# A recommendation tower: pairwise products moved in units, the last block gathered in halves, the dense features written among the pairs

## The diff under test

Gram matrices are made in seven parts: the two blocks of unit 0 in two quadrants each, 32 samples per quadrant over both banks; units 1 and 2 whole, 32 samples in each of four quadrants; then block 6 (16 samples in each of four quadrants) and the two halves of block 7 (16 samples in each of two quadrants). ScalarE's moves and VectorE's predicated copies go in two turns, each with two of the four quadrants of `pairs`; a tile's second move waits until VectorE has chosen in its first. There are 80 moves in place of 128, of which 48 are 32x128 and 32 are 32x64. The ids of block 7 are arranged so that its gathers bring samples 0 to 31 first and 32 to 63 after; its sets have 3, 2, 3 and 1 gathers. The 16 dense features are written into 16 rows of `pairs` that were unused (their weights into the same rows of the first layer's matrix) by four predicated copies on VectorE (one of them in two pieces), and the fifth product of each first-layer tile, with the work that prepared its operands, goes. Copies of the turned sets are divided otherwise between ScalarE and VectorE. The low parts of nine tables are made in two subtractions of 128x512 each.

```diff
+LAST_SETS = ((0, 1, 2), (3, 4), (5, 6, 7), (8,))
...
+for j in range(2, DUOS - 1):
+    at = {}
+    for n, i in enumerate(range(DUO_AT[j + 1], DUO_AT[j + 2])):
+        at[3 + 2 * n] = [(i, FIRST_CHUNKS)]
+        at[4 + 2 * n] = [(i, REST)]
+    LOWS.append(at)
...
+WHOLE, LOWER, UPPER = range(NQ), range(NQ // 2), range(NQ // 2, NQ)
+LARGE, SMALL = 32, 16
+PARTS = [tiles(0, LOWER, 0, LARGE), tiles(BLOCK, UPPER, 0, LARGE), tiles(UNIT, WHOLE, 0, LARGE),
+         tiles(2 * UNIT, WHOLE, 0, LARGE), tiles(3 * UNIT, WHOLE, 0, SMALL),
+         tiles(LAST_BLOCK * BLOCK, LOWER, SMALL, SMALL), tiles(LAST_BLOCK * BLOCK + HALF_BLOCK, UPPER, SMALL, SMALL)]
+PART_SETS = [2, 5, 11, 17, 20, 22, 24]
+PARTS_BEFORE = [0, 0, 2, 3, 4, 4, 4]
...
+SCALAR_SETS = (*range(N_EARLY), 11, 12, 13, 14, 15, 22)
...
+            def choose(p):
+
+                part = PARTS[p]
+                for turn in range(2):
+                    for i, tile in enumerate(part):
+
+                        dve.wait_ge(tile_moved, 2 * tiles_before(p) + turn * len(part) + i + 1)
+                        for q in half_turn(turn):
+                            src, dst = rows_and_places(tile, q, 0)
+                            mask = masks_sb[q * QUAD:(q + 1) * QUAD, 0, :].rearrange("p (c o) -> p c o", o=1)
+                            last = nc.vector.copy_predicated(dst, mask.broadcast_to([QUAD, CHUNKS, tile[3]]), src)
+                        if turn == 0:
+                            last.then_inc(tile_chosen, 1)
+                last.then_inc(chosen, 1)
...
+                return nc.vector.copy_predicated(pairs[:, :, samples], mask.broadcast_to([P, CHUNKS, n]),
+                                                 dense_sb[:, :, samples])
...
-            copy_sets(6)
+            copy_sets(23, 24)
             choose(5)
+            insert_dense(5, LAST_BLOCK * BLOCK - BLOCK, BLOCK + HALF_BLOCK)
             choose(6)
-            copy_sets(7)
-            choose(7)
+            insert_dense(6, LAST_BLOCK * BLOCK + HALF_BLOCK, HALF_BLOCK).then_inc(pairs_ready, 1)
...
+            def move(p):
+
+                act.wait_ge(gram_ready, p + 1)
+                for turn in range(2):
+                    for i, tile in enumerate(PARTS[p]):
+                        if turn:
+
+                            act.wait_ge(tile_chosen, tiles_before(p) + i + 1)
+                        for q in half_turn(turn):
+                            src, dst = rows_and_places(tile, q, HALF)
+                            last = nc.scalar.copy(dst, src)
+                        last.then_inc(tile_moved, 1)
...
+            copy_sets(22)
+            copy_middle(nc.scalar.copy, 22).then_inc(middle_copied, 1)
+            result(1)
+            hidden1(2)
             move(5)
-            hidden2(1)
+            hidden2(2)
             move(6)
...
-                    last = nc.tensor.matmul(sums[m], w1_dense_parts[:, columns], dense_parts[:, samples],
-                                            start=False, stop=True, skip_group_check=True)
...
-            layer1(2, unit_h1_ps)
-            transpose_block(7)
-            gram_block(7)
+            layer1(2, unit_h1_ps, range(M1 - 1))
+            transpose_sets(22)
+            layer1(2, unit_h1_ps, range(M1 - 1, M1))
+            transpose_sets(23)
+            gram_part(5)
+            transpose_sets(24)
             layer2(2)
+            pe.wait_ge(middle_copied, 1)
+            gram_part(6)
+            layer3(2)
             keep_busy(FILL, unit_h1_ps[0])
-            layer3(2)
             layer1(last_unit, last_h1_ps, tile_done=last_h1_done)
```

More of the change, by code:

```diff
@@ L42 @@
 SETS = GATHERS // SET
+BLOCKS = 8
+LAST_BLOCK = BLOCKS - 1
+BY_THREE = tuple(tuple(range(n * SET, (n + 1) * SET)) for n in range(SETS))
+LAST_SETS = ((0, 1, 2), (3, 4), (5, 6, 7), (8,))
+SETS_OF = [BY_THREE] * LAST_BLOCK + [LAST_SETS]
+MIDDLE = GATHERS // 2
+HALF_BLOCK = BLOCK // 2
+PER_LAST = P // HALF_BLOCK
 ROW_BLOCKS = 4
@@ L60, with tiles, tiles_before, block_of @@
 N_EARLY = 6
-LOWS = [{3: (0,)}, {3: (1, 2), 5: (3,), 6: (4,)}]
-LOWS += [{3: range(DUO_AT[j + 1], DUO_AT[j + 1] + 1), 6: range(DUO_AT[j + 1] + 1, DUO_AT[j + 2])}
-         for j in range(2, DUOS - 1)] + [{}]
+ALL = slice(0, HOT_CHUNKS)
+FIRST_CHUNKS, REST = slice(0, HOT_CHUNKS // 2), slice(HOT_CHUNKS // 2, HOT_CHUNKS)
+LOWS = [{3: [(0, ALL)]}, {3: [(1, ALL), (2, ALL)], 5: [(3, ALL)], 6: [(4, ALL)]}]
+for j in range(2, DUOS - 1):
[4 more added lines that the diff above has]
+    LOWS.append(at)
+LOWS.append({})
 HIGHS_FIRST = [ONE_HOTS, ONE_HOTS] + [0] * (DUOS - 2)
 assert SETS * SET == GATHERS and SET * P <= BANK
+def tiles(first, quadrants, at, n):
+    return [(first + i * n, s, at, n) for i, s in enumerate(quadrants)]
+WHOLE, LOWER, UPPER = range(NQ), range(NQ // 2), range(NQ // 2, NQ)
[5 more added lines that the diff above has]
+PARTS_BEFORE = [0, 0, 2, 3, 4, 4, 4]
+def tiles_before(p):
+    return sum(len(part) for part in PARTS[:p])
 def duo_of(i):
     return sum(at <= i for at in DUO_AT[1:])
+def block_of(z):
+    return min(z // SETS, LAST_BLOCK)
+def gathers_of(z):
+    u = block_of(z)
+    return SETS_OF[u][z - u * SETS]
+SCALAR_SETS = (*range(N_EARLY), 11, 12, 13, 14, 15, 22)
 def by_scalar(z):
-    return z < N_EARLY or z % SETS == 1
+    return z in SCALAR_SETS
 def scalar_copies(z):
@@ L85, in vector_copies, with build_tower @@
     return z + 1 - scalar_copies(z)
-def build_tower(nc, table, ids_firsts, hot_tables, hot_ids, row_numbers, dense_spread, w1, behind, w2,
+def build_tower(nc, table, ids_firsts, hot_tables, hot_ids, row_numbers, dense, w1, masks, w2,
                 biases_w3, out):
@@ L153, in build_tower @@
         hot_ps = [hidden_ps, gram_ps]
-        gram = [gram_ps[:, i, :].rearrange("p (g f) -> p g f", f=FEATS) for i in range(2)]
+        gram = gram_ps[:].rearrange("p b (g f) -> p (b g) f", f=FEATS)
         h1_ps = hidden_ps[:, 0, :].rearrange("p (m s) -> p m s", s=UNIT)
@@ L196, in build_tower @@
         gathered = [sem(f"gathered{i}") for i in range(ROW_BLOCKS * SETS)]
+        last_gathered = [sem(f"last_gathered{i}") for i in range(len(LAST_SETS))]
         transposed = sem("transposed")
@@ L199, in build_tower @@
         copied_vector = sem("copied_vector")
+        middle_copied = sem("middle_copied")
         gram_ready = sem("gram_ready")
         tile_moved = sem("tile_moved")
+        tile_chosen = sem("tile_chosen")
+        chosen = sem("chosen")
         pairs_ready = sem("pairs_ready")
@@ L247, in next_tables, with load_dense @@
                     load_table(i)
[L249 to L258, removed]
+            def load_dense():
+                sp.wait_ge(dense_cleared, 1)
+                for c in range(CHUNKS):
+                    first = c * NQ
+                    sp.dma_start(dense_sb[first:first + (NQ - 1) * (QUAD + 1) + 1:QUAD + 1, c, :],
+                                 dense[first:first + NQ, :]).then_inc(dense_in, 16)
             load_ids(0)
@@ L294, in _ @@
                     for k in range(n * SET, (n + 1) * SET):
+                        if u < LAST_BLOCK:
+                            landed = gathered[place * SETS + n]
+                        else:
+                            landed = last_gathered[sum(k > last[-1] for last in LAST_SETS)]
                         pool.indirect_dma_start(
@@ L297, in _ @@
                             bass.IndirectOffsetOnAxis(row_idx[:, u * GATHERS + k:u * GATHERS + k + 1].bitcast(U32), 0),
-                        ).then_inc(gathered[place * SETS + n], 16)
+                        ).then_inc(landed, 16)
         def place(copy, j):
@@ L306, in place_last, with copy_columns @@
             return copy(emb_t[:, half * half_batch:(half + 1) * half_batch, HOT - 1], last_sums[half])
+        def copy_columns(copy, z, first_column, n, feature, first_sample, samples):
+            src = turned[z % TURNED][:].rearrange("p f s -> p (f s)")[:, first_column:first_column + n * samples]
+            return copy(emb_t[:, first_sample:first_sample + samples, feature:feature + n].rearrange("p s f -> p f s"),
+                        src.rearrange("p (f s) -> p f s", s=samples))
         def copy_set(copy, z):
-            u, n = divmod(z, SETS)
@@ new lines, in copy_set @@
+            k = gathers_of(z)[0]
+            if u < LAST_BLOCK:
+                return copy_columns(copy, z, 0, SET * PER_GATHER, HOT + k * PER_GATHER, u * BLOCK, BLOCK)
+            if MIDDLE in gathers_of(z):
+                return copy_columns(copy, z, 0, COLD - k * PER_LAST, HOT + k * PER_LAST, u * BLOCK, HALF_BLOCK)
+            half = k > MIDDLE
+            k -= half * (MIDDLE + 1)
+            return copy_columns(copy, z, 0, len(gathers_of(z)) * PER_LAST, HOT + k * PER_LAST,
+                                u * BLOCK + half * HALF_BLOCK, HALF_BLOCK)
@@ new lines, in copy_middle, with rows_and_places @@
+        def copy_middle(copy, z):
+            n = COLD - MIDDLE * PER_LAST
```

(112 more changed lines are left out.)

108 lines of the change are left out of this document (43 added, 65 removed).

## The computation

```python
# batch 512, 32 features, embeddings of 128 floats, float32 throughout
e = jnp.stack([tbl_f[ids[:, f]] for f in range(32)], axis=1)   # [512, 32, 128]
dot = jnp.einsum('bnd,bmd->bnm', e, e)                         # Gram matrix of each sample
iu, ju = jnp.triu_indices(32, k=1)
z = dot[:, iu, ju]                                             # [512, 496]
h = jnp.concatenate([z, dense_ctx], axis=1)                    # [512, 512], 16 dense columns
h = jnp.maximum(h @ W_top1 + b_top1, 0.0)                      # 512 -> 512
h = jnp.maximum(h @ W_top2 + b_top2, 0.0)                      # 512 -> 256
y = h @ W_top3                                                 # 256 -> 1
```

## The kernel as it stood

| | |
|---|---|
| median of 3 runs | 122.58 us (122.03 to 124.28) |
| profiled execution, its own time | 122.14 us |
| span of the profile | 120.3 us |
| PE, VectorE, ScalarE, GpSimd busy | 92%, 75%, 73%, 64% |
| granted TensorE clock | full in every slice (1.00) |
| 128x1024 subtraction for a low part (L341) | 14 times, mean 1217 ns |
| 128x1024 comparison for one-hots (L334) | 56 of all forms, mean 684 ns |
| VectorE busy from 20 to 30 us, from 30 to 40 us | 10.00 us, 9.85 us |

### Its profile

One profiled execution on the slowest core, in us unless ns is written; L12 is line 12 of the kernel. 1 busy time (PEld: TensorE's weight loads), 2 busy tenths in 40 slices (PEclk: granted clock), 3 DMA queues, 4 the chain that ended last, 5 costly groups with the idle time before them and its releaser, 6 DMA issues.

```text
span 120.3 us, 3894 instructions
## 1 busy us (share of the span) xinstructions
PE 110.7 (92%) x1612; PEld 93.5 (78%) x1612; DVE 90.7 (75%) x216; ACT 87.5 (73%) x210; POOL 77.0 (64%) x78
## 2 busy tenths in 40 slices
PE   4999898999999999999999699999999979797992
PEld 4977455778888888888888599989797849695990
DVE  3549979999999979979534999976999389729001
ACT  4088992994969979889495899568986598367322
POOL 2787878777777777777767777776777765000000
PEclk9999999999999999999999999999999999999999
DMA  2999886959869596695112222121221212000000
GB/s 60 360 402 391 297 275 194 391 192 281 345 157 397 124 353 160 213 397 141 44 44 70 50 53 61 49 64 50 60 57 49 68 49 70 1 5 0 0 5 1
DMA packets 8036, 17.98 MB, mean 149 GB/s; under 512 B 3153, under 2 KB 3921, under 8 KB 7890
## 3 DMA queue, kind: packets, MB, share of 16 engines
q1 hardware_dynamic: 5282, 12.93, 30.4%
q0 software_dynamic: 2304, 4.72, 14.4%
q10 hardware_dynamic: 432, 0.07, 0.3%
HBM read 17.45 MB, written 0.00 MB: 145 GB/s over the span
## 4 chain that ended last, share of the span: by engine, by line
PE 70%; ACT 8%; DVE 6%; POOL 6%; issue 5%; DMA 2%; POOLq 1%; DVEq 0%
PE hidden_ps L560 20%; PE gram_ps L560 16%; PE gram_ps L617 7%; PE hidden_ps L629 6%; PE hidden_ps L525 6%; POOL rows L295 5%; ACT pairs L468 5%; PE turned L543 5%; DVE one_hot L334 4%; PE turned L629 3%; DMA rows<-table_dram,row_idx 2%; DVE low L341 2%; PE hidden_ps L601 2%; PE gram_ps L601 2%; PE gram_ps L695 1%
## 5 line engine op out<-in xcount | busy, mean ns | idle before, releaser
L295 POOL DMA_INDIRECT rows<-table_dram,row_idx x72 | 76.3, 1060 | 23.5 <-issue 21.0
L334 DVE TENSOR_SCALAR one_hot<-hot_id,numbers_sb 128x1024 fp32r<-128x1024 int32 (+1 forms) x56 | 35.0, 684 | 2.8 <-DMA hot_id<-hot_ids_dram 1.5
L370 DVE COPY_PREDICATED pairs<-behind_sb,gram_ps 32x64 f32<-32x64 int32 x128 | 28.8, 225 | 9.7 <-ACT pairs L468 7.9
L468 ACT COPY pairs<-gram_ps 32x64 f32<-32x64 f32 x128 | 26.1, 204 | 6.8 <-PE gram_ps L617 5.0
L410 ACT CAST high<-whole 128x1024 fp32r<-128x1024 f32 x14 | 14.3, 1049 | 11.5 <-PE gram_ps L560 4.7
L341 DVE TENSOR_TENSOR low<-whole,high 128x1024 fp32r<-128x1024 f32 x14 | 17.0, 1217 | 2.3 <-ACT high L410 2.3
L617 PE MATMUL gram_ps<-emb_t 128*32 128x32 f32 x1024 | 13.8, 199 | 2.7 <-issue 1.1
L560 PE MATMUL hidden_ps<-one_hot,high 128*128 128x512 f32 x49 | 15.8, 402 | 0.1
L617 PEld LDWEIGHTS gram_ps<-emb_t 128*32 128x32 f32 x1024 | 11.3, 109 | 5.4 <-issue 3.3
L560 PE MATMUL hidden_ps<-one_hot,low 128*128 128x512 f32 x49 | 15.4, 393 | 0.1
L560 PE MATMUL gram_ps<-one_hot,high 128*128 128x512 f32 x42 | 13.1, 402 | 0.5 <-DVE one_hot L334 0.5
(11 more groups left out here) (66 smaller groups left out, 123.4 us busy)
## 6 DMA issues: line engine op xcount, KB each, us to landing
whole<-hot_tables_dram SPq DMA_DIRECT2D x14, 512.0 KB, 5.1
hot_id<-hot_ids_dram SPq DMA_DIRECT2D x6, 512.0 KB, 3.9
rows<-table_dram,row_idx POOLq DMA_INDIRECT x72, 3.1
w_sb<-w_dram SPq DMA_DIRECT2D x1, 1024.0 KB, 5.0
hot_id<-hot_ids_dram SPq DMA_DIRECT2D x2, 256.0 KB, 3.0
w_sb<-w_dram SPq DMA_DIRECT2D x1, 512.0 KB, 7.7
parts_sb<-spread_high SPq DMA_DIRECT2D x4, 32.0 KB
parts_sb<-spread_low SPq DMA_DIRECT2D x4, 32.0 KB
```

Of the source, the lines that this page charges most:

```text
L295: pool.indirect_dma_start(rows[:, place * GATHERS + k, :], None, table, bass.IndirectOffsetOnAxis(row_idx[:, u * GATHERS + k:u * GATHERS + ...
L334: nc.vector.tensor_scalar(one_hot_of(j, c, n), hot_id[j % 2][:, 0:n], numbers_sb[:, c:c + 1], None, ALU.is_equal).then_inc(one_hot_ready, 1)
L370: last = nc.vector.copy_predicated(dst, mask.broadcast_to([QUAD, CHUNKS, GROUPS]), src)
L468: last = nc.scalar.copy(dst, src)
```

## Expected

Gathers, and behind them the last block's chain to the last unit's first layer, were taken to pace the second half. 2.1 us from its earlier start plus 0.25 from dense products gave 2.3 us: 120.3 us, from 118.6 to 122.8.

## Timing with the edit

The kernel now needs 2.1% more time.

The changed kernel takes 125.07 us (median of 4 runs, 124.70 to 125.46); the kernel before took 122.73 us beside it (4 runs, 122.03 to 124.28). The ratio is 1.021, with a 95% interval of 1.015 to 1.028. It is 2.3 us slower where 2.3 us less were forecast; whether it is slower by more than 2% stays open. The profiled execution took 125.35 us, with a span of 123.5 us.

A forecast was written before the change was run, and what follows sets the result against it.

The forecast's parts named there:

- Gathers pace this stretch, so I count nothing for it: Second half: gathers set the pace, so cheaper moves of whole units (5.1 us a unit, not 6.9) were counted as nothing.
- the last rows: End of the gathers: the last issued at 100.36 us, its rows there at about 103.3 us, unaltered by the change.
- The halves of the last block and the dense copies: Last block: first layer of the last unit from 109.3 us, not 111.45 (2.1), plus 0.25 for dense products; 2.3 us saved.
- the second half's Gram products: Last block, after the last rows: about 0.65 us of products on TensorE, put at 105.7 to 106.4 us.
- layer 2 of unit 2: TensorE, ahead of the second half's Gram products: about 2 us of work from 103.6 us.
- The four dense products: First layer of the last unit: four products of 0.06 us each go, saving 0.25 us.
- The length of the end of that chain: Last block: eight chosen copies, begun after two moves, about 2.5 us with waits; last dense copy perhaps 0.3 us.
- The strongest rival that was named: Slow two-quadrant Gram products and late layers make the last block queue: 124 us; slower by over 2% had chance 0.08.
- Gram products at half the rate in two quadrants: Rival's first part: the last half's products take 1.3 us instead of 0.65; slower by over 2% had chance 0.08.
- The second part of that rival: Turns and strictly ordered whole units delay layers 1 and 2 of units 1 and 2; 124 us with both parts, chance 0.08.
- A 32x128 move: ScalarE's wider move: estimated at 0.32 us, between 0.22 us for 64 elements and 0.74 for 384.
- The halved subtractions for the low parts: Lookups, VectorE nearly full: may cost some tenths of a us, which the wait for gathers should swallow.

## Review

### Why the prediction was wrong

The main cause. Making the Gram products of units 1 and 2 whole, 128 samples at a time, with the order of work that goes with it, costs 3.06 us by the medians and 2.8 by the ratios: with blocks of 64 put back, in the order of before, and all else of the change kept, the kernel took 122.01 us in place of 125.07. With unit 0 left in two quadrants as well it took 122.25 us. By the estimate below, most of this loss is TensorE standing still for its own code.

A unit's Gram products are 512 short records on end, and a block's are 256, mostly with transposes or layers between one block and the next. TensorE's code comes in packets of 16,384 bytes, one for each 256 instructions. At the three long stops TensorE could go on 2.3 to 2.9 us after the fetch had begun (74.27 to 77.14 us, 89.47 to 91.90, 101.86 to 104.11), and the fetch had begun 0.8 to 1.1 us into the block of 256 instructions ahead. These blocks, almost nothing but Gram products, were gone in 1.9, 1.7 and 2.0 us (the first ran from 73.4 to 75.4 us). In the kernel before, the 256 records ahead of the same numbers took 4.8, 7.4 and 2.9 us, and its one long stop of this kind, 1.06 us, fell in unit 0. With blocks of 64 put back, every 256 instructions behind unit 0 took 3.6 us or more. So the changed kernel's TensorE stood still for 1.58, 1.67 and 0.89 us, 4.1 us in all, and for 0.23 us once more; with blocks of 64 its only stop at the end of 256 instructions was one of 0.21 us.

That it is the code is shown by a run with the same work, moved by 28 instructions: the stops came 27 or 28 records earlier, onto the same grid of 256 instructions, their sum grew from 4.4 to 7.0 us, and the kernel took 128.8 us, in part because the granted clock was low for longer. All 21 stops of 0.2 us or more that lie at the end of 256 instructions, in seven traces, stand on this one grid.

This bears on the Trainium skill, "Runtime: NRT & Kernel Launch", section "Instruction fetch mechanics": an engine's code is refilled in 16 KiB blocks of 256 instructions, and crossing a block's end is "mostly hidden". The traces agree on the size of a block, but not on the cost: in the kernel with its code moved, five crossings cost 7.0 us.

How much of the loss is the stops alone stays partly open. Useless products of that length on TensorE, put into the kernel in blocks, cost 2.1 us by the ratios and 2.7 by the medians, with a stop for code of 1.03 us that came with them: of 5.1 us, about half reached the end. By that share the changed kernel's 4.4 us of stops are worth some 2 us of its 3 (an estimate). The rest, not shown by a run of its own, would be the waiting in larger pieces and the order: ScalarE stood idle for 4.92 us ahead of its moves for unit 1 and again for unit 2, the stops of 1.58 and 1.67 us among it. When a fetch begins is open too: with slower work put between the halves of the whole units, 1.57 us were lost behind a block of 256 instructions that had taken 6.9 us, as its successor's fetch began only 0.5 us before its end.

Point by point:

- "Gathers pace this stretch, so I count nothing for it": so the whole units were put at nothing. This is the step that failed. In the changed kernel the last gather was issued at 97.63 us and its rows were in at 99.8, but the last set was turned only at 109.0 us. TensorE's work in its order, its stops for code and the two engines behind it pace the stretch. In the kernel before, the gathers do stand in the chain up to 91.7 us, but TensorE waited for rows for only 0.2 us there, and the last rows, in at 102.6 us (forecast at 103.3, though 100.36 and 2.52 add up to 102.9), lay ready when it came to them at 103.20.
- The halves of the last block and the dense copies were to give 2.3 us. In the kernel in blocks, which keeps both, they gave 0.3 us by the medians (122.01 against 122.27 us of before on the same chip), and the interval of the ratio, 0.995 to 1.001, shows no gain. I had the second half's Gram products at 105.7 to 106.4 us and they came at 107.3: layer 2 of unit 2 was to run from 103.6, but the first half's copies and products, which were no term of the sum, stood ahead of it, 1.2 us of products from 104.14 us alone, and it began at 105.44. The saving on moves, 8 in place of 16 (1.87 us against 3.47), was spent on the first half's products and on layer 2 ahead of the second. The first layer of the last unit began at 111.67 us, against 111.45 before. The four dense products that are gone from it were put at 0.25 us; it took 3.65 us in place of 4.05.
- The length of the end of that chain was right: from the start of the last 8 moves to the end of the dense copy it took 2.7 us (112.31 to 115.05), where I had 2.8 (2.5 and 0.3).
- The strongest rival that was named had two parts. The first, Gram products at half the rate in two quadrants: for the last block it nearly holds (1.1 to 1.2 us for 32 samples against 1.29 us for 64 in four quadrants). For unit 0 it cost little, 2.16 us a block to the next work against 1.76 in blocks and four quadrants, and cheaper moves made up for it (122.25 against 122.01 us).
- The second part of that rival, late layers 1 and 2 behind the whole units and 124 us, was the outcome: unit 2's first layer began at 102.51 us, against 99.44 with blocks of 64. It was given too small a chance, 0.08 for slower by over 2%. Its reason was the strict order; the stops for code were not thought of, so the time came near by a mechanism that was only partly seen.
- A 32x128 move was estimated at 0.32 us, with a copy of VectorE (0.74 us for 384 elements) as its upper point; 16 took 4.36 us, 0.27 each. ScalarE's busy time fell, and the kernel was no faster for it.
- The halved subtractions for the low parts did no harm: the first Gram products began at 63.37 us in the changed kernel and at 62.95 in the one in blocks, against 63.17 before.
- The fall of the clock is not the cause. TensorE's granted clock was at half of full (1.2 GHz) from 77.1 to 80.5 us, at the end of the stop of 1.58 us, but of the four executions the one with the full clock took 124.80 us and those without 124.70 to 125.46. In the profiled executions of three of the experiments (the code moved by 28 instructions, slower work between the halves of the whole units, unit 0 in four quadrants) it fell for 6.8 us, behind or within idle stretches of 1.6 to 2 us, and there it added to their times.

### What to carry to other kernels

Long runs of very short instructions have a price that no busy time shows: look for "issue" gaps on the engine that is the bottleneck, and for packets of the instruction queue shortly before them. Break such runs up into shorter ones among slower work: blocks of 64 samples did that here. Slower work in the middle of a whole unit did not (126.3 to 128.5 us); it moved the stops. And time a version with a few dozen instructions more before an edit is judged, since 28 more, with the fall of the clock that came along, made this kernel 3% slower. Before gathers or any DMA are called the pace, check that something waits for the last one; here its rows lay ready for 9 us.

### What the runs showed of the hardware

Code for TensorE came in packets of 16,384 bytes, one for each 256 instructions, in 0.9 to 1.5 us each. At the three long stops TensorE went on 1.3 to 1.6 us after the packet had come in. In all traces the stops for code fell at the ends of the same blocks of 256 instructions, behind blocks that had run in 1.6 to 3.4 us (the two over 3 us were followed by stops of only 0.2 us), and once behind one that had taken 6.9 us, where the fetch had begun late. Waits added in front of products cost few instructions: 128 of them made the program longer by 28. And a tile of 32x128 in place of 32x64 made a ScalarE copy from PSUM only 0.05 us longer (0.27 us against 0.22).
